# Gathers with 127, 124, 120 and 126 indices in every second chunk, and the 15 rows left out fetched one by one

### What does this kernel compute?

```python
h = silu(emb @ mlp_w0 + mlp_b0); h = silu(h @ mlp_w1 + mlp_b1)
w = (h @ mlp_w2 + mlp_b2).reshape(-1, 4, MUL)      # weights of each edge, from its length
xs = s @ W_up0 / sqrt(MUL)                         # projection of each node
xv = einsum('nmc,mk->nkc', v, W_up1) / sqrt(MUL)
ss, vv = xs[senders], xv[senders]                  # the gather: one row of 512 B for each edge
...                                                # m0..m3 from w, ss, vv and the edge's unit vector
msg = segment_sum(mid, receivers, num_segments=num_nodes)
out = layernorm(x + (msg @ W_out) / 16)
```

### Which lines change?

In odd chunks, the last one excepted, the four gathers of the last group (tiles 24 to 27) take only the first 127, 124, 120 and 126 indices. The 15 rows left out (1, 4, 8 and 2) are fetched by SyncE. At the end of its part of the even chunk before, it loads 15 sender numbers from a new input into one partition, reads them into registers, and issues 15 DMAs of one row, each at an address from a register. VectorE waits for these as well before the last group of an odd chunk. That is 55 times four shorter gathers, and 55 times 15 DMAs. `by_part_row(node)` is the one row of `table` at that number.

```diff
+PICKED = {24: 127, 25: 124, 26: 120, 27: 126}
+LATE = [(v, p) for v, n in PICKED.items() for p in range(n, P)]
...
+        late = sb("late", [1, 16], I32)
...
+            def fetch_late(k, at):
+
+                if from_chunk(at, 2):
+                    sp.wait_ge(late_rows, 16 * len(LATE) * k)
+                sp.dma_start(late[:, :], late_src[bass.ds(k, 1), :]).then_inc(late_loaded, 16)
+                if at == 0:
+                    for ring in range(RING):
+                        sp.wait_ge(proj_saved[ring], 16 * len(range(ring, NODE_GROUPS, RING)))
+                else:
+                    sp.wait_ge(msg_ready, GROUPS * 2 * k)
+                    sp.sem_inc(late_free, 1)
+                sp.wait_ge(late_loaded, 16 * (k + 1))
+                sp.sem_inc(late_free, 1)
+                _, picked = nc.values_load_multi_w_load_instructions(
+                    late[0:1, 0:len(LATE)], engines=(mybir.EngineType.SP,), min_val=0, max_val=NODES - 1,
+                    skip_runtime_bounds_check_because="the senders are nodes")
+                for (v, p), node in zip(LATE, picked):
+                    g, i = divmod(v, GT)
+                    sp.dma_start(rows[1][g][p:p + 1, i, :], by_part_row(node)).then_inc(late_rows, 16)
+
+            def by_part_row(node):
+
+                return table[bass.ds(node, 1), :]
...
                 sp.dma_start(leftover[:, bass.ds(c * V, V)], left_col[b][:, :]).then_inc(left_saved[b], 16)
+                if b == 0 and has_next(at, 2):
+                    fetch_late(k, at)
...
-                        pool.indirect_dma_start(rows[b][g][:, v - g * GT, :], None,
+                        n = PICKED.get(v, P) if b == 1 and at != CHUNKS - 1 else P
+                        pool.indirect_dma_start(rows[b][g][0:n, v - g * GT, :], None,
                                                 x[:, :] if is_raw(at, g) else table[:, :],
-                                                bass.IndirectOffsetOnAxis(ap=idx[b][:, col:col + 1], axis=0))\
+                                                bass.IndirectOffsetOnAxis(ap=idx[b][0:n, col:col + 1], axis=0))\
                             .then_inc(gathered[b][g], 16)
...
                     dve.wait_ge(gathered[b][g], 16 * GT * k + 16 * len(group_tiles(at, g)))
+                    if b == 1 and g == GROUPS - 1 and at != CHUNKS - 1:
+                        dve.wait_ge(late_rows, 16 * len(LATE) * (k + 1))
```

More of the change, by code:

```diff
@@ L61, in spread, with build @@
     return ap.unsqueeze(axis).broadcast_to(shape)
-def build(nc, x, x_cols, src, src_cols, dst, edge_attr_3, edge_weight, edge_pack, lengths, consts, out):
+def build(nc, x, x_cols, src, src_cols, dst, edge_attr_3, edge_weight, edge_pack, lengths, consts, late_src, out):
     src2 = src.rearrange("(t p) -> t p", p=P)
@@ L219, in build @@
         rows_free = sem("rows_free")
+        late_loaded = sem("late_loaded")
+        late_free = sem("late_free")
+        late_rows = sem("late_rows")
         gathered = [[sem(f"gathered{b}{g}") for g in range(GROUPS)] for b in range(2)]
@@ L1205, in laid_out @@
         scale[p0:p0 + MUL, half] = math.sqrt(3.0) / 128
+    by_chunk = tiles(a["src"], np.zeros(spare, a["src"].dtype))
+    late = np.zeros((CHUNKS // 2, 16), a["src"].dtype)
+    for i, (v, p) in enumerate(LATE):
+        late[:, i] = by_chunk[1::2, v % 2 * T + v // 2, p]
     put("earlier")[...] = lanes[:, None] > lanes[None, :]
@@ L1211, in laid_out @@
         dst=dst, edge_attr_3=attr, edge_weight=r, edge_pack=pack,
-        lengths=np.concatenate([r, np.zeros(spare, r.dtype)]).reshape(CHUNKS, 16, GROUP), consts=const)
+        lengths=np.concatenate([r, np.zeros(spare, r.dtype)]).reshape(CHUNKS, 16, GROUP), consts=const,
+        late_src=late)
 def kernel(**inputs):
```

### What does the profiler show before the change?

How to read it: one execution, slowest core, us unless ns; L and a number is a source line. 1 busy time by engine, 2 the same in 40 slices (tenths; PEclk the granted TensorE clock), 3 DMA queues, 4 the chain that set the end, 5 groups by cost and what they waited for, 6 DMA issues and landing times. The chain is left out here.

```text
span 3936.6 us, 57890 instructions
## 1 busy us (share of the span) xinstructions
PE 3037.6 (77%) x14060; PEld 1946.9 (49%) x14284; DVE 2718.6 (69%) x7754; ACT 1369.0 (35%) x2130; POOL 2954.1 (75%) x3129
## 2 busy tenths in 40 slices
PE   7887877777777777777777787777777777777777
PEld 6555544544445454444544454444545444544444
DVE  4776666667766777766777666766667766677766
ACT  4333333333333333333333333333333333333332
POOL 6777777777777777777777777777777777777775
PEclk9898788888788888888878888888888888888888
DMA  7222222222222222222222222222222222222221
GB/s 261 60 61 58 60 60 63 63 61 64 63 63 64 61 63 63 63 64 63 61 64 63 63 63 61 64 63 63 64 61 63 64 63 64 63 61 64 63 64 55
DMA packets 217616, 264.95 MB, mean 67 GB/s; under 512 B 107470, under 2 KB 163234, under 8 KB 217330
## 3 DMA queue, kind: packets, MB, share of 16 engines
q0 software_dynamic: 100000, 205.00, 18.7%
q1 hardware_dynamic: 116434, 52.91, 4.9%
q10 hardware_dynamic: 1152, 6.69, 0.4%
HBM read 242.51 MB, written 28.23 MB: 69 GB/s over the span
## 5 line engine op out<-in xcount | busy, mean ns | idle before, releaser
L452 POOL DMA_INDIRECT rows<-projected,idx x3089 | 2919.3, 945 | 947.3 <-issue 934.5
L581 PE MATMUL win_ps<-msg,one_hot 128*64 128x256 f32 x6250 | 989.0, 443 | 819.7 <-DVE msg L952 810.1
L741 ACT ACTIVATE h<-hid_ps,const 128x448 f32<-128x448 f32 x896 | 568.1, 634 | 1440.0 <-PE hid_ps L544 873.2
L581 PEld LDWEIGHTS win_ps<-msg,one_hot 128*64 128x64 f32 x6250 | 422.9, 151 | 1276.0 <-DVE msg L952 924.2
L565 PE MATMUL w_ps<-const,h 128*128 128x256 f32 x3136 | 965.1, 438 | 35.5 <-issue 35.5
L939 DVE TENSOR_TENSOR dot<-rows,unit_ps 128x384 f32<-128x384 f32 x784 | 430.5, 549 | 752.8 <-DMA rows<-projected,idx 751.8
L565 PEld LDWEIGHTS w_ps<-const,h 128*128 128x128 f32 x3136 | 709.0, 226 | 98.0 <-issue 0.3
L946 DVE TENSOR_REDUCE dot_sum<-dot 128x128 f32<-128x384 f32 x784 | 456.3, 582 | 0.0
L948 DVE TENSOR_TENSOR msg<-w_ps,rows 128x384 f32<-128x384 f32 x784 | 428.6, 547 | 0.0
L952 DVE TENSOR_TENSOR msg<-msg,unit_ps 128x384 f32<-128x384 f32 x784 | 427.9, 546 | 0.0
L943 DVE TENSOR_TENSOR msg<-w_ps,rows 128x256 f32<-128x256 f32 x784 | 328.4, 419 | 141.1 <-PE w_ps L565 137.8
(11 more groups left out here) (81 smaller groups left out, 1837.3 us busy)
## 6 DMA issues: line engine op xcount, KB each, us to landing
rows<-projected,idx POOLq DMA_INDIRECT x3089
old_sum<-node_sum SPq DMA_DIRECT2D x112, 64.0 KB
node_sum<-new_sum SPq DMA_DIRECT2D x112, 64.0 KB
pack<-in_edge_pack SPq DMA_DIRECT2D x112, 57.5 KB
xT<-in_x_cols ACTq DMA_DIRECT2D x7, 896.0 KB, 14.5
ln_in<-node_sum SPq DMA_DIRECT2D x98, 64.0 KB, 1.9
node_sum<-in_x SPq DMA_DIRECT2D x1, 6250.0 KB
out_nodes<-ln_out SPq DMA_DIRECT2D x97, 64.0 KB
```

The costliest lines, as they stand in the source:

```text
L452: pool.indirect_dma_start(rows[b][g][:, v - g * GT, :], None, x[:, :] if is_raw(at, g) else table[:, :], bass.IndirectOffsetOnAxis(ap=idx[ ...
L581: last = nc.tensor.matmul(win_ps[s * WINDOW:(s + 1) * WINDOW, 0:MSG], one_hot[b][:, v, :], msg[g][:, v - g * GT, 0:MSG], start=v < 2, stop ...
L741: nc.scalar.activation(to[:, i * HCOL:(i + 1) * HCOL], hid_ps[n % 2][:, 0:HCOL], ACT.Silu, bias=constant("bias01")[:, layer:layer + 1]).th ...
```

### What were the times without the change?

| | |
|---|---|
| median of 3 runs (lowest to highest) | 3933.27 us (3932.43 to 3937.06) |
| the profiled execution's own time | 3938.54 us |
| its span in the profile | 3936.6 us |
| busy: TensorE matmul, GpSimd, VectorE, ScalarE | 77%, 75%, 69%, 35% of the span |
| granted TensorE clock over the span | 0.831 of full speed |
| gathers (indirect DMA issues) | 3125 |

### What was expected?

GpSimd's issue of gathers was taken to bound the kernel, at 3933 us before; +44 us for slower issue less 6 us for fewer indices, about +38 us, gave 3971 us, 8 times in 10 between 3908 and 4090.

### Faster or slower?

The edit cost 2.9% of the run time.

The changed kernel took 4047.41 us (median of four runs, 4046.21 to 4049.47) against 3933.34 us before: a ratio of 1.0288 with a 95% interval of 1.0275 to 1.0301, so 114 us slower. Its profiled execution has a span of 4044.3 us.

A forecast was written before the change was run, and what follows sets the result against it.

The forecast's parts named there:

- GpSimd's issue bounds the kernel: Gathers on GpSimd: 3125 at 0.945 us busy and 0.30 us gap, about 3900 of 3933 us, waiting for nobody.
- SyncE's part hides: SyncE's 15 fetches, perhaps 15 to 20 us with load and register reads, fit its idle time; rows wanted after about 32 us.
- Fewer indices save 6 us: GpSimd's issue: if proportional to indices, 825 fewer at 7.4 ns each save 6 us; if fixed, nothing.
- The even divisor deals the rows to few engines: Gather transfers: if dealt by an even divisor, 127 rows go to one engine, 3.8 us against 1.25 us between gathers.
- the gather of 124: Shorter gather in the last group: 124 rows on four engines take 0.9 us and cost nothing.
- about 0.2 us a gather: GpSimd's slower, uneven issue of the 220 shorter gathers, likeliest case, estimated between zero and the bound: +44 us.
- The sum of +38 us: Whole kernel: +44 us for slower issue of the shorter gathers, less 6 us for fewer indices.
- The bound of 138 us: GpSimd waiting for the one-engine transfer of 127 rows: 2.5 us each, 138 us over 55 chunks.
- The other side: GpSimd's issue cost falls with indices and engines served, say 0.1 us a gather, giving 3911 us; faster by over 0.2%: 0.34.

### Why was the prediction right in its direction and wrong in its size?

The main cause: GpSimd issues gathers back to back and is the limit of this kernel, and its issue of one gather grows with the rows that fall to one DMA engine: the number of rows over its largest divisor up to 16. Four gathers of 127, 124, 120 and 126 rows took 2.55, 1.30, 0.98 and 0.99 us on GpSimd in place of 0.94 each; 55 times the 2.04 us more is 112 us, of 114 us measured. The cause is separated from its surroundings: with all gathers at 128 indices and SyncE's fetches kept, the time was 3934.04 us against 3934.46 us, and in other orders and at other counts the issue times went with the divisor.

All the counts measured, with the largest divisor up to 16:

| indices | divisor | rows for each | issue on GpSimd, us |
|---|---|---|---|
| 112 | 16 | 7 | 0.92 to 0.93 |
| 128 | 16 | 8 | 0.94 |
| 120 | 15 | 8 | 0.98 to 0.99 |
| 126 | 14 | 9 | 0.98 to 1.00 |
| 121 | 11 | 11 | 1.01 |
| 125 | 5 | 25 | 1.21 |
| 124 | 4 | 31 | 1.28 to 1.30 |
| 122 | 2 | 61 | 1.66 |
| 113 | 1 | 113 | 2.36 |
| 127 | 1 | 127 | 2.54 to 2.55 |

From 61 rows to 113 rows the issue grows by 0.70 us, 13.5 ns a row; from 113 to 127 by about 0.18 us, 13 ns a row, and 113 and 127 have the same divisor, 1. The issue depends on the third column, hardly on the first; the 0.04 us between 128 and 120, which both give eight rows to each engine, don't come of it. The packets carry the same divisor. The ten counts fall in order by it, and the row packets have the sizes of that many equal parts: for each chunk of the changed kernel 56 of 4096 B, 5 of 3584 B and 14 of 512 B, with 121, 125, 122 and 113 rows 54 of 4096 B, 2 of 2560 B, 11 of 1536 B and 6 of 512 B.

The small packets beside those with rows are 293 a chunk with 127, 124, 120 and 126 rows, and 391 with 121, 125, 122 and 113. Of the gathers that stand apart, 120 rows have 1 of them, 126 have 4, 121 have 10, 125 have 44, 124 have 48 and 122 have 112 (beyond the 16 of 4 B), and one fit gives these and both sums. Whether GpSimd's time goes into making them isn't shown, and which engine got which packet isn't known here.

Point by point:

- GpSimd's issue bounds the kernel, so only its cost of the 220 gathers counts: right. Its idle time stayed (947.3 us before, 946.1 after) and its gathers' busy time rose by 110 us, for 114 us of time.
- SyncE's part hides: right. The same 15 fetches in 55 chunks, with all gathers at 128 indices, left the time at 3934.04 us against 3934.46 us. Its cost was put at 15 to 20 us a chunk and was 9.4 us: the 15 issues came 0.40 us apart and not 0.6 (6.07 us in place of 9), and the load and the register reads took 3.3 us.
- Fewer indices save 6 us: wrong. The gain from 16 indices fewer in one gather was 0.01 to 0.02 us where proportion asks 0.12. With the four gathers at 112 indices and the rest left unfetched the kernel took 3930.80 us, not the 3908 us that proportion asks.
- The even divisor deals the rows to few engines: right in the deal, wrong in the way it costs. The prediction had GpSimd wait for one engine to move 127 rows, 3.8 us, and took 2.5 us for each as the upper bound. No row of the kernel before showed such a deal: it was the author's supposition, and the packets of the changed kernel bear it out. GpSimd didn't wait for that: during the 2.55 us of the issue only the 32 packets of the gather before moved, and the first packet of the 127 rows came 0.68 us after its end. The price is in the issue itself, 1.61 us for the 127. The transfer itself took 3.7 us here, from the first row packet at 2021.34 us to the end of the last at 2025.07. That the 3.8 us lie near it is luck: of the 32 packets of a gather of 128, half are of 4 B (0.009 us each), and 127 rows are 16 packets of up to eight rows; at the 0.227 us that one of 4096 B took on average in the kernel before, that is an estimate of 3.6 us. And the gather of 124, priced at nothing since four engines could move its rows in time (0.9 us; 1.16 us in the median of the run in the other order), cost 0.36 us of issue. Those of 120 and 126 cost 0.04 to 0.05 us each.
- The size: this is the step that failed, the price of a shorter gather's issue on GpSimd. The term "about 0.2 us a gather", set between zero and the bound without a row that carried it, measured 2.04 / 4 = 0.51 us, so that +44 us was +112 us, with the saving of 6 us not there. The sum of +38 us became +114 us. The bound of 138 us, worked out from a cause that wasn't at work, only happened to lie near.
- The other side, an issue that gets cheaper with fewer engines: wrong. With one engine it was dearest, 2.36 us for 113 rows against 0.94 us for 128 on sixteen.

Reordering settles one rival, that GpSimd paid for a change of shape and then recovered: the same counts in the order 126, 120, 124, 127 took 0.98, 0.99, 1.28 and 2.54 us (4047.61 us in all), so the place in the group doesn't set the cost.

### What carries over to other kernels?

Where GpSimd's issue of indirect DMAs is the limit, divide the number of indices by its largest divisor up to 16: the issue grew with that quotient, by about 13 ns for each, and not with the number of indices. Multiples of 16 were the cheapest here (112 and 128), and counts with a divisor of 14 or 15 cost only 0.04 to 0.05 us more; a single row taken from 128 costs 1.6 us. Taking 16 rows away saved 0.01 to 0.02 us of 0.94. To win time here one would have to issue fewer gathers, not shorter ones; that wasn't tried.

### What did the runs show of the hardware that was not expected?

- GpSimd's issue of an indirect gather costs about 13 ns for each row that one engine gets (1.66 us at 61 rows on each of two, 2.36 at 113 and 2.54 at 127 on one).
- The rows of a gather move in equal parts, as many as the largest divisor up to 16, each in packets of up to eight rows. The row packets of 127 rows followed one another, those of 124 rows were four at once, where gathers of 128 had up to 16 under way.
- A gather whose rows don't divide by 16 makes small packets beside those with rows: 293 for the four gathers of 127, 124, 120 and 126 rows, 391 for those of 121, 125, 122 and 113. Four gathers of 112 or 128 rows have none beyond their 64 packets of 4 B.
- A count that uses 15 or 14 engines costs 0.04 to 0.05 us over the full sixteen (0.98 to 1.00 us against 0.94), and the first two full gathers after a group with uneven counts 0.01 us (medians 0.957 and 0.955 us against 0.944). What causes these two small terms is open.
- The packets of a gather begin about 0.7 us after its issue has ended, for 127 rows (issue 2.55 us, first packet 0.68 us behind it) as for 128 (0.94 us, 0.70 to 0.72 us where the queue was empty).
- Fifteen small fetches by SyncE at addresses from registers are issued 0.40 us apart (6.07 us for 15), beside gathers on GpSimd that don't feel them.
